# Three of six down blocks as half-precision products, with a straight-line program, in a transformer layer on one core

## What was changed

The down blocks 0, 1 and 2 (two shared, one routed) become three float16 products for each token tile. For that the down weights are scaled by a power of two found from their largest magnitude; blocks 0 to 2 are split into high and low parts (`down_parts`), the others are only scaled (`down_unit`). ScalarE writes each of those squares twice, once as float32 and once as float16, and GpSimd subtracts the two for the low part (`low_part`). The last normalisation moves from VectorE to ScalarE, as `z * rstd + z_shift`, and GpSimd computes `z_shift`. The hardware loops of all engines become straight code. The first loads are spread over two queues anew, the bias products are made later, fewer warm-up products stand ahead of the first scores, and the calls in the steps, the start and the end are put in another order.

```diff
+SPLIT = (0, 1, 2)
...
+        down_parts = sb("down_parts", [P, 2, NS, E], F16)
+        down_unit = sb("down_unit", [P, max(NB - NS, 1), E])
...
+        r2_parts = [sb(f"r2_parts{i}", [P, 2, T], F16) for i in range(NSLOT)]
...
+        def after_r2_read(eng, q, b):
+
+            if b % NB in SPLIT:
+                after(eng, r2_lo, NS, q.k, SPLIT.index(b % NB) + 1 + b // NB * NS)
+            else:
+                after(eng, down_done, NB, q.k, b + 1)
...
             sp.dma_start(wq_sb[:], Wq).then_inc(scores_in, 16)
-            sp.dma_start(wk_sb[:], Wk).then_inc(scores_in, 16)
+            sp.dma_start(bk_sb[:], column(bk)).then_inc(bk_in, 16)
+            sp.dma_start(bq_sb[:], column(bq)).then_inc(biases_in, 16)
             sp.dma_start(wvr[:, 0:E], WvT).then_inc(values_in, 16)
             sp.wait_ge(xT_in[0], 16)
             sp.dma_start(gate_sb[:], gateT).then_inc(ups_in, 16)
             sp.dma_start(up_sb[:], up).then_inc(ups_in, 16)
+            sp.dma_start(down_sb[:], down).then_inc(downs_in, 16)
             sp.dma_start(xT[1][:], XT[1]).then_inc(xT_in[1], 16)
             sp.dma_start(x_sb[0][:], tokens(X, 0)).then_inc(x_in[0], 16)
             sp.dma_start(gbias[:], row(gate_bias).to_broadcast([P, NX])).then_inc(experts_in, 16)
-            sp.dma_start(down_sb[:], down).then_inc(experts_in, 16)
...
-            for k in range(4):
+            for k in range(SEQ + 3):
...
+            def low_part(q, b):
+
+                i = SPLIT.index(b)
+                after(pool, r2_set, NB, q.k, b + 1)
+                pool.tensor_tensor(r2_parts[i % NSLOT][:, LO], r2[b % 3][:], r2_parts[i % NSLOT][:, HI], ALU.subtract)\
+                    .then_inc(r2_lo, 1)
...
-                token_scale(q.k, 1, z_scale)
+                pool.tensor_tensor(var_eps[1][:], mean_var[1][:, :, 1], eps_ln[:], ALU.add).then_inc(z_scale, 1)
+                pool.tensor_scalar(neg_mean[:], mean_var[1][:, :, 0], -1.0, 0.0, ALU.mult, ALU.add).then_inc(z_scale, 1)
+                after(pool, z_scale, 4, q.k, 1)
+                pool.tensor_tensor(rstd[1][:], var_eps[1][:], minus_half[:], ALU.pow).then_inc(z_scale, 1)
+                after(pool, z_scale, 4, q.k, 3)
+                pool.tensor_tensor(z_shift[:], neg_mean[:], rstd[1][:], ALU.mult).then_inc(z_scale, 1)
...
                 root_of_weight(C)
+                low_part(C, 0)
+                low_part(C, 1)
+                z_rstd(D)
+                low_part(C, 2)
                 scale_values(A)
-                z_rstd(D)
...
-            with pool.Fori(1, SEQ // 4) as turn:
-                for n in range(4):
-                    step(seq(turn, n), seq(turn, n - 1), seq(turn, n - 2), seq(turn, n - 3))
+            for k in range(4, SEQ):
+                step(s[k], s[k - 1], s[k - 2], s[k - 3])
...
+            act.dma_start(wk_sb[:], Wk).then_inc(scores_in, 16)
             act.dma_start(xT[0][:], XT[0]).then_inc(xT_in[0], 16)
-            act.dma_start(bk_sb[:], column(bk)).then_inc(biases_in, 16)
-            act.dma_start(bq_sb[:], column(bq)).then_inc(biases_in, 16)
...
                 act.mul(up_parts[:, HI], up_sb[:], over2[:, 1:2]).then_inc(parts_hi, 1)
+                for i, b in enumerate(SPLIT):
+                    last = act.mul(down_parts[:, HI, i], down_sb[:, b], over2[:, 2:3])
+                last.then_inc(parts_hi, 1)
+                for i, b in enumerate(WHOLE):
+                    act.mul(down_unit[:, i], down_sb[:, b], over2[:, 2:3]).then_inc(parts_hi, 1)
...
+            def normalise_z(q):
+
+                after(act, z_scale, 4, q.k, 4)
+                after(act, stored[q.par], 16, q.half, 16)
+                for t in range(NT):
+                    last = act.activation(z_out[q.par][:, t, :], z_sb[:, t, :], ACT.Identity, bias=z_shift[:, t:t + 1],
+                                          scale=rstd[1][:, t:t + 1])
+                last.then_inc(z_set, 1)
...
-                after(act, down_done, NB, q.k, b - 2)
-                act.activation(r2[b % 3][:], g_sb[b % 2][:], ACT.Square).then_inc(r2_set, 1)
+                after_r2_read(act, q, b - 3)
+                if b in SPLIT:
+                    i = SPLIT.index(b)
+                    act.activation(r2[b % 3][:], g_sb[b % 2][:], ACT.Square)
+                    after(act, down_done, NB, q.k, SPLIT[i - NSLOT] + 1 + (i - NSLOT) // NS * NB)
+                    act.activation(r2_parts[i % NSLOT][:, HI], g_sb[b % 2][:], ACT.Square).then_inc(r2_set, 1)
+                else:
+                    act.activation(r2[b % 3][:], g_sb[b % 2][:], ACT.Square).then_inc(r2_set, 1)
...
-            for n, w in enumerate((gate_sb, up_sb)):
+            for n, w in enumerate((gate_sb, up_sb, down_sb)):
+                if n == 2:
+                    dve.wait_ge(downs_in, 16)
...
+                prepared(dve.tensor_tensor(up_unit2[:], floor2[:, 1:2], floor2[:, 1:2], ALU.mult))
+                prepared(dve.scalar_tensor_tensor(out=ffn_unit[:], in0=up_unit2[:], scalar=8.0, in1=floor2[:, 2:3],
                                                   op0=ALU.mult, op1=ALU.mult))
...
+                dve.wait_ge(parts_hi, 2 + len(WHOLE))
+                for i, b in enumerate(SPLIT):
+                    last = dve.scalar_tensor_tensor(out=down_parts[:, LO, i], in0=down_sb[:, b], scalar=over2[:, 2:3],
+                                                    in1=down_parts[:, HI, i], op0=ALU.mult, op1=ALU.subtract)
+                prepared(last)
...
-            def normalise_z(q):
-
-                after(dve, z_scale, 2, q.k, 2)
-                after(dve, stored[q.par], 16, q.half, 16)
-                for t in range(NT):
-                    last = dve.tensor_scalar(z_out[q.par][:, t, :], z_sb[:, t, :], mean_var[1][:, t, 0:1], rstd[1][:, t:t + 1],
-                                             ALU.subtract, ALU.mult)
-                last.then_inc(z_set, 1)
...
-            keep_warm(18)
+            keep_warm(28)
...
             def down_block(q, b):
-                after(pe, r2_set, NB, q.k, b + 1)
                 if b == 0:
                     after(pe, z_sum, 1, q.k, 0)
-                for t in range(NT):
-                    last = pe.matmul(bank_y[:, t * E:(t + 1) * E], r2[b % 3][:, t * P:(t + 1) * P], down_sb[:, b],
-                                     start=(b == 0 and t == 0), stop=(b == NB - 1), skip_group_check=True)
+                if b in SPLIT:
+                    i = SPLIT.index(b)
+                    after(pe, r2_lo, NS, q.k, i + 1)
+                    for t in range(NT):
+                        for n, (w, r) in enumerate(PRODUCTS):
+                            last = pe.matmul(bank_y[:, t * E:(t + 1) * E], r2_parts[i % NSLOT][:, r, t * P:(t + 1) * P],
+                                             down_parts[:, w, i], start=(b == 0 and t == 0 and n == 0),
+                                             stop=(b == NB - 1 and n == 2), skip_group_check=True)
+                else:
+                    after(pe, r2_set, NB, q.k, b + 1)
+                    for t in range(NT):
+                        last = pe.matmul(bank_y[:, t * E:(t + 1) * E], r2[b % 3][:, t * P:(t + 1) * P],
+                                         down_unit[:, WHOLE.index(b)], start=(b == 0 and t == 0), stop=(b == NB - 1),
+                                         skip_group_check=True)
                 last.then_inc(down_done, 1)
 
             def step(A, B, C, D):
                 project(A)
                 attend(B)
                 up_block(C, 0)
+                up_block(C, 1)
                 values(A, 0)
+                down_block(D, 3)
                 scores(A, 0)
-                down_block(D, 3)
-                up_block(C, 1)
+                down_block(D, 4)
+                down_block(D, 5)
                 scores(A, 1)
-                down_block(D, 4)
+                values(A, 1)
+                turn_x1(B)
                 up_block(C, 2)
-                values(A, 1)
+                turn_root(C)
+                up_block(C, 3)
                 scores(A, 2)
-                down_block(D, 5)
-                up_block(C, 3)
+                down_block(C, 0)
                 scores(A, 3)
-                turn_root(C)
-                down_block(C, 0)
-                turn_x1(B)
                 up_block(C, 4)
                 down_block(C, 1)
                 up_block(C, 5)
                 gate_logits(B)
                 down_block(C, 2)
...
-            keep_warm(7)
             project(s[0])
-            keep_warm(20)
+            bias_products()
+            values(s[0], 0)
+            scores(s[0], 0)
+            values(s[0], 1)
+            scores(s[0], 1)
+            project(s[1])
+            scores(s[0], 2)
             turn_largest()
-            scores(s[0], 0)
-            scores(s[0], 1)
-            values(s[0], 0)
-            scores(s[0], 2)
             scores(s[0], 3)
-            values(s[0], 1)
             spread_largest()
-            project(s[1])
```

(205 more changed lines are left out.)

163 lines of the change are left out of this document (74 added, 89 removed).

## The computation

```python
q, k, v = X @ Wq.T + bq, X @ Wk.T + bk, X @ Wv.T + bv
s = q @ k.T / sqrt(128)                    # -inf where key index > query index
y = X + softmax(s, axis=-2) @ v            # softmax over the queries
x = layernorm(y)
scores = sigmoid(x @ gate.T)               # 8 experts in 2 groups
cw = 2.5 * (weights of the 2 best experts of the best group, normalised, by scores + gate_bias)
routed = sum over experts e of cw[:, e] * (relu(x @ up[e].T) ** 2 @ down[e].T)     # width 64 each
shared = relu(x @ shared_up.T) ** 2 @ shared_down.T                                # width 256
out = layernorm(x + routed + shared)
```

## Where the time went without the edit

| | before |
|---|---|
| median time (3 runs) | 304.6 us (303.53 to 304.75) |
| profiled execution, its own time | 304.65 us |
| its span | 302.7 us |
| TensorE products busy (PE) | 286.5 us, 95% |
| TensorE weight loads (PEld) | 225.6 us, 75% |
| VectorE (DVE) | 250.5 us, 83% |
| ScalarE (ACT) | 160.9 us, 53% |
| GpSimd (POOL) | 86.2 us, 28% |
| chain that ended last | PE 74%, DVE 9%, issue 7%, ACT 4%, POOL 2%, DMA 1% |

### One profiled run, no edit

One profiled execution on the slowest core, in us unless ns is written; L12 is line 12 of the kernel. 1 busy time (PEld: TensorE's weight loads), 2 busy tenths in 40 slices (PEclk: granted clock), 3 DMA queues, 4 the chain that ended last, 5 costly groups with the idle time before them and its releaser, 6 DMA issues.

```text
span 302.7 us, 7409 instructions
## 1 busy us (share of the span) xinstructions
PE 286.5 (95%) x2108; PEld 225.6 (75%) x2108; DVE 250.5 (83%) x945; ACT 160.9 (53%) x374; POOL 86.2 (28%) x191
## 2 busy tenths in 40 slices
PE   6988999999999999998999999998999999999990
PEld 6664778877778777876787777876877878786780
DVE  0479988798989798868989899869998989898964
ACT  2145656566563756637365655635665563736740
POOL 2002313242314233221333322133332214234211
PEclk9999999999999999999999999999999999999997
DMA  4412111030302103030120303030030301001011
GB/s 119 160 38 69 39 34 35 3 105 2 105 3 58 50 0 106 1 106 0 38 67 0 105 0 104 1 82 24 1 105 0 105 0 35 1 1 37 1 53 53
DMA packets 20670, 13.96 MB, mean 46 GB/s; under 512 B 1440, under 2 KB 18336, under 8 KB 20640
## 3 DMA queue, kind: packets, MB, share of 16 engines
q1 hardware_dynamic: 20064, 13.32, 15.2%
q10 hardware_dynamic: 576, 0.33, 0.4%
HBM read 9.45 MB, written 4.19 MB: 45 GB/s over the span
## 4 chain that ended last, share of the span: by engine, by line
PE 74%; DVE 9%; issue 7%; ACT 4%; POOL 2%; DMA 1%; POOLq 0%; DVEq 0%; SPq 0%
PE bank_y L1058 21%; PE bank_h L1050 17%; PE bank_o L1006 11%; PE bank_s L993 9%; PE bank_a L971 4%; DVE g_sb L648 3%; PE bank_b L1033 2%; ACT rootT L426 2%; PE bank_a L985 2%; PE bank_b L985 2%; DVE stats L694 2%; PE bank_b L1024 1%; ACT probsT L394 1%; PE bank_o L945 1%; DMA wk_sb<-Wk 1%
## 5 line engine op out<-in xcount | busy, mean ns | idle before, releaser
L1058 PE MATMUL bank_y<-down_sb,r 128*128 128x128 f32 x768 | 102.9, 279 | 0.1
L1058 PEld LDWEIGHTS bank_y<-down_sb,r 128*128 128x128 f32 x768 | 94.0, 192 | 11.7 <-issue 7.0
L437 ACT ACTIVATE r<-g_sb 128x512 f32<-128x512 f32 x96 | 59.9, 627 | 32.0 <-PE bank_y L1058 20.7
L1050 PE MATMUL bank_h<-x1T,up_parts 128*128 128x512 f16 x276 | 74.5, 379 | 1.7
L648 DVE SCALAR_TENSOR_TENSOR g_sb<-bank_h,rootT 128x512 f32<-128x512 f32 x60 | 39.5, 677 | 10.5 <-ACT rootT L426 10.2
L993 PE MATMUL bank_s<-xT,wT 128*128 128x512 f32 (+3 forms) x120 | 43.2, 445 | 1.8 <-ACT probsT L394 1.8
L1006 PEld LDWEIGHTS bank_o<-vn,probsT 128*128 128x128 f32 x320 | 38.0, 192 | 5.9 <-issue 5.7
L1050 PEld LDWEIGHTS bank_h<-x1T,up_parts 128*128 128x128 f16 x276 | 25.8, 98 | 18.6 <-DVE g_sb L648 4.7
L394 ACT ACTIVATE probsT<-bank_s,shift 128x512 f32<-128x512 f32 (+3 forms) x60 | 31.8, 534 | 13.8 <-DVE shift L671 13.6
L326 POOL TENSOR_TENSOR vn<-v_sb,prob_inv 128x512 f32<-128x512 f32 x15 | 15.6, 1040 | 80.1 <-DVE prob_inv L676 80.1
L1006 PE MATMUL bank_o<-vn,probsT 128*128 128x128 f32 x320 | 38.4, 275 | 0.0
(11 more groups left out here) (113 smaller groups left out, 376.5 us busy)
## 6 DMA issues: line engine op xcount, KB each, us to landing
x_sb<-X SPq DMA_DIRECT2D x16, 256.0 KB, 3.2
out<-z_out SPq DMA_DIRECT2D x16, 256.0 KB, 2.4
xT<-XT SPq DMA_DIRECT2D x15, 256.0 KB, 2.8
up_sb<-up SPq DMA_DIRECT2D x1, 384.0 KB, 4.0
down_sb<-down SPq DMA_DIRECT2D x1, 384.0 KB, 5.4
xT<-XT ACTq DMA_DIRECT2D x1, 256.0 KB, 3.4
wq_sb<-Wq SPq DMA_DIRECT2D x1, 64.0 KB, 3.0
wk_sb<-Wk SPq DMA_DIRECT2D x1, 64.0 KB, 3.2
```

Source lines behind the costliest of these rows:

```text
L437: act.activation(r2[b % 3][:], g_sb[b % 2][:], ACT.Square).then_inc(r2_set, 1)
L1050: last = pe.matmul(up_bank(q, b)[:], up_parts[:, w, b], x1T[q.par][:, x], start=(n == 0), stop=(n == 2))
L1058: last = pe.matmul(bank_y[:, t * E:(t + 1) * E], r2[b % 3][:, t * P:(t + 1) * P], down_sb[:, b], start=(b == 0 and t == 0), stop=(b == NB ...
```

## A guess before measuring

The prediction took TensorE, busy for 95% of the span, to bound the middle of the kernel. Its terms summed as 304.6 - 11 - 1.5 - 2 + 0.5 = 290.6 us; it predicted 290.5 us, range 284 to 299.

## On the chip

The edit saved 2.7% of the run time.

The changed kernel takes 296.15 us (median of 5 runs, 295.36 to 296.87) against 304.6 us before: ratio 0.9728 (time after over time before), 95% interval 0.9701 to 0.9754, 8.4 us faster.

The account below looks back on a forecast made before the run.

Parts of the forecast that it names:

- main term: Down blocks on TensorE: half-precision products save 0.17 to 0.29 us a block, 8 to 14 us over 48 blocks, taken as 11.
- No engine in the middle took TensorE's place: Middle: with the added work ScalarE reaches some 212 us, GpSimd about 140, VectorE loses 21.8; none passes TensorE.
- The loop and the order: Whole kernel: no loop and the new order may close small gaps, 2 us off, the least certain term.
- The start: the forecast took 1.5 us off: Ahead of the first scores: fewer warm-up products than twenty (2.10 us), but down-weight maximum and scaling added; 1.5 us off.
- The end: put at 0.5 us more: End of the kernel: a longer chain of GpSimd and ScalarE adds about 0.5 us.
- the way to the other side: Between gating and down block: TensorE waits 1 us in each of 16 sequences, weight loads eat the gain; about 310 us; slower 0.11.

## Review

### Why the prediction was right in its main term and wrong at both ends

**The main cause: the half-precision down blocks on the engine that is full.** With the three blocks put back to float32 and all the rest left changed, the kernel took 305.09 us against 296.15, and a step 17.03 us against 16.33. So the products are worth 8.9 us, as much as the whole measured gain of 8.4 us within the intervals; the other parts of the change come to +0.2% in sum (ratio 1.0022, 0.9994 to 1.005), which cannot be told from nothing.

**Their size.** The forecast took 11 us, 0.23 us a block, for 48 blocks. A block saved 0.70 / 3 = 0.23 us in the twelve middle steps, just as taken. What failed was to count all 48: in the trace, the 36 blocks of the steps gave 8.5 us (204.54 to 196.05 us), so of the 8.9 us some 0.4 is left for the twelve blocks at the start and the end. The end grew from 36.86 to 38.46 us although it holds shorter products: TensorE waits there for the roots of the last sequence, 2.77 us with the half-precision products and 1.97 us without them, so that a shorter product lengthens the wait. The start shrank from 61.90 to 59.19 us, but 1.6 us of that is the granted clock (the share of its full clock that TensorE was given), which was at its lower level in the attention of sequence 1 in the profile without the products (4.08 us against 2.45). The wait for the roots without them:

```profile
286.34 0.66 PE L1084 MATMUL bank_b<-ident,root_wide 128*128 128x128 f32 x4 [1.97 <-ACT root_wide L458]
```

**No engine in the middle took TensorE's place, as forecast.** ScalarE was put at about 212 us and has 207.5, GpSimd at about 140 and has 146.5. TensorE's waits between 60 and 265 us come to 0.3 us, none of them within the twelve steps, so the second square and the subtraction are hidden there.

**The loop and the order: put at 2 us together, it was more.** In the twelve steps straight code alone gave 2.3 us (210.88 to 208.54 us) and the rest of the change without the products another 4.0 (to 204.54). The kernel before with straight code took 301.84 us, 2.7 us less: at two turns of the loop VectorE stood still for 2.48 and 2.36 us, and TensorE ran dry behind it for 0.86 and 0.74 us. The Trainium skill ("Runtime: NRT & Kernel Launch", Instruction fetch mechanics) says that a taken branch out of the window of fetched instructions makes the engine wait for the fetch; the trace fits that, with one instruction transfer in each of those two stretches, though it does not show for which engine, and with no gap where the loop is left. The rest of the change, without loop and without products, then took a step from 17.38 to 17.03 us. Most of that, 0.34 us, is one gap: with straight code alone, TensorE goes from turning `x1` to the next up block in 0.77 us, since it waits for gating; in the changed kernel without the products, in 0.43. The two kernels' timelines, straight code alone first:

```profile
139.52 0.60 PE L1003 MATMUL bank_o<-ident,x 128*128 128x128 f32 x4
140.29 0.82 PE L1040 MATMUL bank_h<-x1T,up_parts 128*128 128x512 f16 x3 [0.17 <-DVE g_sb L639]
```

```profile
139.79 0.60 PE L1064 MATMUL bank_o<-ident,x 128*128 128x128 f32 x4
140.22 0.81 PE L1102 MATMUL bank_h<-x1T,up_parts 128*128 128x512 f16 x3
```

Whether the new order or the relieved VectorE closed it was not tried apart.

**The start: the forecast took 1.5 us off, and it grew by 1.7.** The start is all that stands ahead of the first product of sequence 4. The step that failed is to count the warm-up products that went and not what stands behind them. Up to the first attention the gain came, and more: it starts at 15.70 us instead of 18.39. At the second attention 0.7 us of it is left (29.27 against 29.99 us), and the step of sequence 4 starts 1.7 us later. TensorE stands idle for 8.1 us of the start, before for 4.7. From the kernel with straight code to the changed one without half-precision products, the start grew from 56.88 to 61.90 us, 1.7 us of it the lower clock in the second attention (4.08 us against 2.39).

VectorE now splits the up and down weights ahead of the first normalisation (0.99 and 0.88 us), and TensorE waits 2.99 us for that normalisation. What ended last ahead of it was GpSimd: its first addition took 0.88 us beside the split, 0.20 us with the split moved back, and VectorE stood idle for 0.49 us until GpSimd's `rstd` was there.

```profile
22.64 1.11 DVE L788 TENSOR_SCALAR x<-y_sb,mean_var,rstd 128x128 f32<-128x128 f32 x4 [0.49 <-POOL rstd L321]
```

Two remedies did not help. With the split moved back the kernel took 297.53 us: the wait shrank to 2.12 us, but the split then made the gate 0.7 us later, and in its profile the clock was low in the second attention. With warm-up products in the wait it took 296.72 us, since a second wait of 1.70 us ahead of the gate stayed. So the start is a chain over VectorE, ScalarE and GpSimd in which one moved piece doesn't count; which of the new pieces lengthened it most stays open. Beside it, the granted clock fell to 0.50 behind these waits in the profile of the changed kernel and of four of its five variants. In the two profiles of the kernel before, with loops and with straight code, it stays at 1.00 from 15 us to TensorE's last product. Its price is 1.75 us where it hits the attention of sequence 1: the step of sequence 4 at 60.43 against 58.68 us, with the same program up to there.

**The end: put at 0.5 us more, it was 4.2.** The end runs from the attention of sequence 15. The forecast counted only the longer last normalisation. From the last sum to the end that is 8.23 us against 7.41 (285.47 to 293.7, and 295.29 to 302.7), 0.8 us. What it missed is the in-order TensorE: the roots of the last sequence are turned ahead of three up blocks that need no root, TensorE waits 2.77 us, and at the lower clock behind it six up products take 2.77 us instead of 1.46. With the roots behind the up blocks the end was 1.5 us shorter in both traces that have it (36.98 and 36.96 against 38.46 and 38.52), and of two kernels timed side by side that differ in this alone, the one with the roots behind took 295.5 us against 296.72. That leaves about 1.9 us of the 4.2, which no run took apart; with the roots moved TensorE still waits 3.2 us in the end, before 0.3. Here the way to the other side that the forecast named, square and subtraction between gating and a down block, came true in small: with the wait for the roots gone, TensorE waited 1.50 us for the subtraction. The time of about 310 us that the forecast gave for that way does not follow from its terms, which come to 304.6 + 16 - 1.5 - 2 + 0.5 = 317.6 us.

**The total is in part luck.** In the profiles the loop and the order gave 6.3 us in the twelve steps where 2 had been taken, and start and end together cost 5.8 us where they had been taken to give 1.0. These two errors go against each other, and so the time came inside the range, 5.6 us above the sum of 290.6.

### What to carry to other kernels

Count a cheaper operation only where its engine is full: what it saves in the stretches in which the engine waits, at the start and the end, is not there to be had. In this kernel extra work on other engines was free in the middle and made TensorE wait at the end. Price the start and the end by the wait that ends last, not by the pieces taken out: a piece off the chain gives nothing, and one moved wait comes up at the next in-order call. Compare the starts of two profiles before comparing their times, since a fall of the clock that comes in some executions only is as large as the effect looked for.

### What the runs showed of the hardware

A half-precision product of 128 columns with weights of its own takes 0.67 / 12 = 0.056 us from start to start, a float32 one 1.84 / 8 = 0.23 us, about four times as much. The Trainium skill ("TensorE: Matmul & The Clock Gate", Wait — 56ns, not 53.3ns?) gives 55.6 ns from start to start for back-to-back products of 128 columns at the full clock; the trace agrees, here with a weight load for each product.

In two kernels whose programs differ only at the end, the granted clock fell at the start from 2.4 to 1.2 GHz in one execution (0.50 from 30 to 32 us) and stayed at 1.00 in the other, behind a wait of 1.70 us in both. The Trainium skill ("TensorE: Matmul & The Clock Gate", What's actually happening) says of the slow products at a kernel's start that their number varies between runs of one kernel; here the same shows in the middle of a kernel, with 1.75 us between the two.

A GpSimd addition of four elements a partition took 0.88 us while VectorE formed the low part of the up weights from two inputs in SBUF, and 0.20 us when that operation stood elsewhere. GpSimd and VectorE in the changed kernel, then GpSimd with the split moved:

```profile
20.41 0.88 POOL L319 TENSOR_TENSOR var_eps<-mean_var,eps_ln 128x4 f32<-128x4 f32 x1 [17.53 <-DVE mean_var L768]
...
20.25 0.99 DVE L623 SCALAR_TENSOR_TENSOR up_parts<-up_sb,over,up_parts 128x768 f16<-128x768 f32 x1
```

```profile
20.51 0.20 POOL L319 TENSOR_TENSOR var_eps<-mean_var,eps_ln 128x4 f32<-128x4 f32 x1 [17.61 <-DVE mean_var L768]
```

The addition ends at 21.29 us, just behind VectorE's 21.24. The Trainium skill ("SBUF — State Buffer", SBUF: two separate sides) says that such a VectorE operation and GpSimd hold their shared ports in turn, each for the whole instruction; the trace agrees.
